# A twelve-block transformer kernel: small-head attention with heads in row groups of 32, masks moved to other engines

**Profiler page.** How to read it: one execution, slowest core, us unless ns; L and a number is a source line. 1 busy time by engine, 2 the same in 40 slices (tenths; PEclk the granted TensorE clock), 3 DMA queues, 4 the chain that set the end, 5 groups by cost and what they waited for, 6 DMA issues and landing times. The chain is left out here.

```text
span 1897.9 us, 21581 instructions
## 1 busy us (share of the span) xinstructions
PE 1598.9 (84%) x7245; PEld 995.8 (52%) x7245; DVE 1209.1 (64%) x2558; ACT 914.6 (48%) x1633; POOL 429.1 (23%) x362
## 2 busy tenths in 40 slices
PE   4888699996999999987946996978798988699787
PEld 2443377772444444456833554866575755344443
DVE  4664699994566666646564555647786967666344
ACT  2566377782344444423322663335565756266422
POOL 2221233320000000003221322214243432322110
PEclk8899799997999999998766998778989989799879
DMA  6000111101222333300013000001010000300000
GB/s 203 17 1 1 67 34 45 34 1 34 67 67 67 76 77 78 70 1 4 1 45 67 1 1 7 1 15 64 12 45 23 23 1 1 67 1 1 1 1 11
DMA packets 28562, 63.13 MB, mean 33 GB/s; under 512 B 6667, under 2 KB 9125, under 8 KB 27941
## 3 DMA queue, kind: packets, MB, share of 16 engines
q1 hardware_dynamic: 28021, 60.59, 11.7%
q10 hardware_dynamic: 432, 1.18, 0.3%
HBM read 26.62 MB, written 0.52 MB: 14 GB/s over the span
## 5 line engine op out<-in xcount | busy, mean ns | idle before, releaser
L1132 DVE TENSOR_REDUCE neg_max<-bank 128x1 f32<-128x512 f32 (+3 forms) x384 | 216.0, 618 | 146.0 <-PE bank L1035 90.8
L1196 ACT ACTIVATE probs<-bank 128x512 f32<-128x512 f32 (+3 forms) x384 | 192.5, 544 | 119.8 <-PE bank L1066 76.8
L1710 PE MATMUL bank<-operands,KS 128*128 128x512 f32 x768 | 224.4, 402 | 12.8 <-DVE operands L1750 12.7
L1750 DVE TENSOR_TENSOR operands<-att_feat,operands 128x512 fp32r<-128x512 f32 x256 | 224.1, 875 | 0.5
L1760 DVE TENSOR_TENSOR att_feat<-att_feat,bank 128x512 f32<-128x512 f32 x256 | 175.2, 685 | 49.0 <-ACT att_feat L1734 39.2
L1693 PE MATMUL bank<-QM,KS 128*128 128x512 f32 x512 | 205.5, 405 | 0.0
L1035 PE MATMUL bank<-KS,QM 96*128 96x512 f32 (+3 forms) x384 | 163.4, 476 | 43.7 <-ACT KS L1186 36.7
L1018 POOL TENSOR_SCALAR KS<-att_feat,consts 96x512 fp32r<-96x512 f32 x72 | 111.3, 1560 | 297.5 <-PE bank L1066 153.0
L1710 PEld LDWEIGHTS bank<-operands,KS 128*128 128x128 f32 x768 | 140.4, 188 | 57.9 <-DVE operands L1750 29.1
L1066 PE MATMUL bank<-QM,KS 128*128 128x512 f32 (+3 forms) x384 | 148.9, 421 | 24.4 <-ACT QM L1177 22.1
L1722 ACT CAST operands<-att_feat 128x512 fp32r<-128x512 f32 x256 | 156.8, 613 | 9.7 <-DVE att_feat L1760 9.6
(11 more groups left out here) (300 smaller groups left out, 2850.1 us busy)
## 6 DMA issues: line engine op xcount, KB each, us to landing
probs<-in_experts SPq DMA_DIRECT2D x32, 512.0 KB, 3.4
KS<-operands SPq DMA_DIRECT2D x96, 128.0 KB, 2.4
att_feat<-operands SPq DMA_DIRECT2D x63, 128.0 KB, 3.1
sel<-operands SPq DMA_DIRECT2D x48, 128.0 KB, 2.4
QM<-operands SPq DMA_DIRECT2D x24, 128.0 KB, 2.4
gate_parts<-operands SPq DMA_DIRECT2D x24, 128.0 KB, 2.4
weights<-in_weights SPq DMA_DIRECT2D x1, 2560.0 KB, 16.5
weights<-in_weights SPq DMA_DIRECT2D x1, 1992.0 KB, 7.3
```

The costliest lines, as they stand in the source:

```text
L1132: ins = dve.tensor_reduce(o, bank[:, MX_BANKS[n % NX], 0:keys], X_AXIS, ALU.max, negate=True)
L1196: act.activation(probs[:, kt % 2, j, lo:S], bank[:, ST_BANKS[m % NS], lo:S], ACT.Exp, scale=scale).then_inc(*exp_done.up())
L1710: ins = pe.matmul(bank[:, 6 + hf, :], weight_part(n, w)[:, fs], h_part[:, m % 4, x, :].bitcast(F32R), start=False, stop=(n == first + expe ...
L1750: dve.tensor_tensor(h_part[:, i % 4, 1, :].bitcast(F32R), h_buf[:, i % 3, :], h_part[:, i % 4, 0, :], ALU.subtract).then_inc(*lo_ok.up())
```

**Old kernel.**

| quantity | before |
|---|---|
| median of 3 runs | 1899.14 us |
| the profiled execution | 1899.66 us, span 1897.9 us, mean granted clock 0.904 |
| TensorE matmul busy | 1598.9 us (84%) |
| VectorE busy | 1209.1 us (64%) |
| ScalarE busy | 914.6 us (48%) |
| GpSimd busy | 429.1 us (23%) |
| first small-head attention, projection and units | about 23 to 178 us of the span |
| second (causal) | about 997 to 1131 us |
| third | about 1612 to 1778 us |

**Reference program.**

```python
x = layernorm(x + L0_attn(x))     # layernorm of x first, q, k, v with a bias
...
x = layernorm(x + L2_attn(x))     # rotary by position, causal
...
x = layernorm(x + L3_attn(x))     # rotary by head, q, k, v with a bias
...
# each of the three, 16 heads of 8 features:
score = einsum('bhqd,bhkd->bhqk', Q, K) / sqrt(8)
score = score - 1e10 * (1 - causal)        # L2_attn only
attn = einsum('bhqk,bhkd->bhqd', softmax(score), V)
out = merge_heads(attn) @ W_out
```

**Modification.**

- Projection and attention are one stage. Units go batch by batch, and the second batch is projected after the first maxima of unit 0 are issued.
- The stacked transfers and masked key copies are gone. A matmul with constant matrices spreads the parts of four heads, so that each head takes 24 rows of its own group of 32 partitions, and ScalarE copies the result from PSUM, queries and keys, once per unit. Maxima and scores are then matmuls over 32 partitions, one per head.
- The maxima enter the queries by matmuls that accumulate on a copy of the query rows, and ScalarE copies 128 x 512 values instead of 8 x 512.
- Two heads' scores fill two neighbouring banks, and one exponential covers both.
- Maxima run further ahead, the first six of unit 1 before the scores of unit 0. Two filler matmuls precede each maximum of the lead-in, one every eighth later.
- In the causal attention VectorE adds the mask in the instruction that takes the maximum. The score tiles get no mask; GpSimd sets the diagonal block of the exponentials to zero above the diagonal, and the value matmuls wait for it.
- The rotations use column-swapped weights (second attention) or weights folded on GpSimd in the norm stage before (third).
- Constants are loaded in three pieces, and some constant rows are set on GpSimd beside a norm stage instead of on VectorE in the ternary stage.

```diff
-    def attention_stage(scale, causal=False, guard=False):
...
+    def attention_stage(source, w_qkv, bq, bk, bv, turned=False, folded=False, causal=False, guard=False):
...
         NJ = 4
-        units = [(b, g) for g in range(4) for b in range(B)]
...
+        def stacked(u, n):
+            if n == 1:
+                return k_all[:, u, :]
+            tile, at = (sel_flat, u) if u < 4 else ((gate_parts, u - 4) if u < 6 else (x_lo, u - 6))
+            return tile[:, at * S:(at + 1) * S]
...
+        def max_tile(u, i):
+
+            q, j = divmod(i, NJ)
+            return q, (j + 2) % NJ
...
+                def expand(u):
+                    b, g = units[u]
+                    r = slice(32 * g, 32 * g + 32)
+                    s_free(("expand", u))
+                    for n in range(2):
+                        pe.wait_ge(*lo_done.at(2 * b + n + 1))
+                        to = bank[:, s_bank(("expand", u)) + n, :]
+                        pe.matmul(to, rows_of[n][0][r, :], his[n][r, tok(b)], start=True, stop=False)
+                        pe.matmul(to, rows_of[n][1][r, :], los[n][r, tok(b)], start=False, stop=True
+                                  ).then_inc(*ex_done.up())
+
+                def max_one(u, i, fillers=0):
+                    q, j = max_tile(u, i)
+                    if i == 0:
+                        pe.wait_ge(*stack_done.at(2 * u + 2))
+                    m_free(("max", u, i))
                     keys = (q + 1) * P if causal else S
-                    kr = slice(0, 96)
-                    ins = pe.matmul(bank[:, MX_BANKS[n % NX], 0:keys], query_op(u, j)[kr, q * P:(q + 1) * P],
-                                    key_op(u, j)[kr, 0:keys], start=True, stop=True)
-                    if causal:
-                        ins = pe.matmul(bank[:, MX_BANKS[n % NX], q * P:(q + 1) * P], identb[:, :], causal_s[:, :],
-                                        start=False, stop=True, skip_group_check=True)
+                    r = slice(32 * j, 32 * j + 32)
+                    to = m_bank(("max", u, i))
+                    for _ in range(fillers):
+                        keep_clock(pe, to)
+                    ins = pe.matmul(to[:, 0:keys], stacked(u, 0)[r, q * P:(q + 1) * P], stacked(u, 1)[r, 0:keys],
+                                    start=True, stop=True)
                     ins.then_inc(*mx_done.up())
...
-                def turn_maxima(u):
+                def place_maxima(u):
+
                     pe.wait_ge(*mp_done.at(u + 1))
-                    misc_free(pe, u - 1)
+                    s_free(("rows", u))
+                    if u == 0:
+                        pe.wait_ge(*late_used.at(2))
+                    at = s_bank(("rows", u))
+                    pe.matmul(bank[:, at, :], ident_r, stacked(u, 0), start=True, stop=False, skip_group_check=True)
                     for q in range(QT):
-                        ins = pe.transpose(bank[0:8, MISC, q * P:(q + 1) * P], max_parts[:, q, :].bitcast(F32), ident)
+                        ins = pe.matmul(bank[:, at, q * P:(q + 1) * P], max_flat[:, q, :], ident_r, start=False,
+                                        stop=True, skip_group_check=True)
                     ins.then_inc(*mt_done.up())
 
-                def scores(u, n):
-                    kt, j = divmod(n, NJ)
-                    m = u * NG + n
-                    if n == 0:
+                def scores(u, s):
+                    kt, jj = divmod(s, 2)
+                    if s == 0:
                         pe.wait_ge(*m_ready.at(u + 1))
-                    if m >= NS:
-                        pe.wait_ge(*exp_done.at(m - NS + 1))
+                    s_free(("scores", u, s))
                     lo = kt * P if causal else 0
-                    st = bank[:, ST_BANKS[m % NS], :]
-                    ins = pe.matmul(st[:, lo:S], key_op(u, j)[:, kt * P:(kt + 1) * P], query_op(u, j)[:, lo:S],
-                                    start=True, stop=True)
-                    if causal:
-                        ins = pe.matmul(st[:, lo:lo + P], identb[:, :], causal_st[:, :], start=False, stop=True,
-                                        skip_group_check=True)
+                    for a in range(2):
+                        j = 2 * jj + a
+                        r = slice(32 * j, 32 * j + 32)
+                        to = bank[:, s_bank(("scores", u, s)) + a, :]
+                        ins = pe.matmul(to[:, lo:S], stacked(u, 1)[r, kt * P:(kt + 1) * P], QM[r, u % 2, lo:S],
+                                        start=True, stop=True)
                     ins.then_inc(*st_done.up())
...
+                project_values(1)
+                for u in range(2):
+                    expand(u)
+                for i in range(3):
+                    max_one(0, i, 2)
+                pe.wait_ge(*stack_done.at(4 if turned else 2))
+                for n in range(2):
+                    for swapped in range(2 if turned else 1):
+                        project(1, n, swapped, late)
+                for i in range(3, NT_M):
+                    max_one(0, i, 2)
+                for i in range(2 * AHEAD):
+                    if i == 2:
+                        place_maxima(0)
+                    max_one(1, i, 2)
                 for u in range(NU):
-                    for n in range(NG):
-                        scores(u, n)
-                        if n % NJ == 1 and u * QT + n // NJ >= 1:
-                            values(*divmod(u * QT + n // NJ - 1, QT))
-                        if u + 1 < NU:
-                            for i in maxima_of(n):
-                                max_step(u + 1, i)
-                        if n == RESULT and u >= 1:
+                    for s in range(NS):
+                        scores(u, s)
+                        if s % 2 == 1 and u * QT + s // 2 >= 1:
+                            values(*divmod(u * QT + s // 2 - 1, QT))
+                        for v, i in maxima_of(u, s):
+                            max_one(v, i, i % 8 == 0)
+                        if s == TURN and u >= 1:
                             turn_result(u - 1)
-                        if n == FLUSH and u >= 1 and flush_of(u - 1):
+                        if s == EXPAND and u + 2 < NU:
+                            expand(u + 2)
+                        if s == FLUSH and u >= 1 and flush_of(u - 1):
                             flush(u - 1)
-                        if n == TURN and u + 1 < NU:
-                            turn_maxima(u + 1)
...
+                def rotate(b, n):
+                    f = feats[n][:, tok(b)]
+                    tmp = y_feat[:, tok((b + n) % 2)]
+                    sig = (proj, late)[b]
+                    dve.wait_ge(*sig.at(2 * n + 1))
+                    dve.tensor_tensor(f, feat_bank(n), K("l2_cos"), ALU.mult).then_inc(*step_sig.up())
+                    dve.wait_ge(*sig.at(2 * n + 2))
+                    step(dve.tensor_tensor(tmp, feat_bank(n, True), K("l2_sin"), ALU.mult))
+                    if b == 1:
+                        dve.sem_inc(*late_used.up())
+                    dve.tensor_tensor(f, f, tmp, ALU.add).then_inc(*turned_done.up())
...
+                def reduce_one(u, i):
+                    q, j = max_tile(u, i)
                     keys = (q + 1) * P if causal else S
-                    dve.wait_ge(*mx_done.at(n + 1))
-                    o = neg_max[:, q, j:j + 1]
-                    ins = dve.tensor_reduce(o, bank[:, MX_BANKS[n % NX], 0:keys], X_AXIS, ALU.max, negate=True)
-                    ins.then_inc(*mx_used.up())
-                    return ins
+                    dve.wait_ge(*mx_done.at(u * NT_M + i + 1))
+                    if causal:
+                        top, tile = neg_max[:, u % 2, q, j:j + 1], m_bank(("max", u, i))[:, 0:keys]
+                        dve.tensor_tensor_reduce(out=att_feat[:, 1 + m_at["max", u, i] % 3, 0:keys], in0=tile,
+                                                 in1=causal_row[:, S - keys:S], scale=1.0, scalar=-HUGE, op0=ALU.add,
+                                                 op1=ALU.max, accum_out=top).then_inc(*mx_used.up())
+                        return
+                    dve.tensor_reduce(neg_max[:, u % 2, q, j:j + 1], m_bank(("max", u, i))[:, 0:keys], X_AXIS, ALU.max,
+                                      negate=True).then_inc(*mx_used.up())
...
+                def copy_rows(u):
+                    at = s_bank(("expand", u))
+                    act.wait_ge(*ex_done.at(2 * u + 1))
+                    act.copy(stacked(u, 0), bank[:, at, :]).then_inc(*stack_done.up())
+                    act.wait_ge(*ex_done.at(2 * u + 2))
+                    act.activation(stacked(u, 1), bank[:, at + 1, :], ACT.Identity, bias=K("one_rows")
+                                   ).then_inc(*stack_done.up())
+
+                def query_rows(u):
                     act.wait_ge(*mt_done.at(u + 1))
```

(151 more changed lines are left out.)

403 lines of the change are left out of this document (217 added, 186 removed).

**Outcome.** Change in run time: +0.92%.

The changed kernel takes 1919.1 us, the median of 4 runs (1903.51 to 1944.23), against 1898.43 us (1895.84 to 1900.28) before: ratio 1.0092, 95% interval 1.0054 to 1.0131. It is about 1% slower, clear of the noise of this comparison though less than 2%, where 1775 us had been forecast. The spread is part of the result: the four runs of before lie within 4.4 us (two later sets of seven within 17 and 19 us), the four of the changed kernel over 41 us, and the slower ones have the lower mean granted clock (0.865 in the run of 1903.51 us, 0.853 and 0.855 in those of 1918.33 and 1919.87, 0.840 in that of 1944.23; 0.904 in the profile of before).

The account below looks back on a forecast made before the run. VectorE, or ScalarE beside it, was to bound the units at 12 us; savings of 36 (first attention), 32 (causal), 46 (third) and 6 (start and ternary stage), together 120 to 125 us, gave 1775 us, range 1735 to 1820.

Parts of the forecast that it names:

- the 120 to 125 us that were forecast: Whole kernel: savings of 36 us in the first attention, 32 causal, 46 third, 6 in the start and ternary stage.
- The way to the other side: Both wide stages: half clock, row groups not overlapping, each 110.0 us becomes about 215; kernel about 2035 us; slower 0.04.
- the rest, which was to save 45: In the half-clock case, everything outside the two wide stages: saves 45 us while those two stages lose 180.
- the 6 forecast: The start of the kernel and the ternary stage: together a saving of 6 us.

**Why the prediction was wrong.**

A unit below is one batch and four heads, of which an attention has eight; the lead-in is what comes before the first scores of an attention.

**The clock, the main cause.** The forecast took TensorE's clock to stay near full (0.98 in the units of the kernel before) when the contraction of its matmuls for maxima and scores shrinks from 96 or 128 rows to 32. That step failed: the profiled run has 0.50 for all or part of 15 of the 21 distances between units. The first attention has it from about 60 to 132 us, the causal one from about 1045 to the end but for one short rise, the third in stretches between 1648 and 1728 us. With the same instructions and waits but a contraction over 128 partitions, the clock is 1.00 in the units and the kernel takes 1820.05 us, where the changed kernel takes 1919.1 us. With every such matmul 32 rows wide and in one and the same group of 32 partitions, the clock is 0.50 in the units and the kernel takes 2074.65 us. (The outputs of these two kernels are not the reference's; their instructions and waits are the changed kernel's.) So it is the narrowness that loses the clock here, and not the overlap of the four groups.

The loss can be added up from the units of the profiled run: 3 units of the first attention take 68.4 us instead of 3 x 14.95, 6 of the causal one 104.6 us instead of 6 x 12.3, and 5 of the third, where the clock is at half for part of the time, 95.1 us instead of 5 x 14.95. That is 23.6 + 30.8 + 20.4 = 75 us, and 1903.5 - 75 = 1829 us is an estimate of what the change would take with its units at full clock, near the 1820 us measured with wide matmuls.

So the clock is not the whole miss. 1829 us saves about 70 of the 120 to 125 us that were forecast, and lies outside the range of 1735 to 1820 us too. By the same units, the first attention would have given 15 us and not 36, the causal one 15 and not 32, the third 24 and not 46. The two sections on the unit and the lead-in say where that part of the sum was too large.

The Trainium skill (TensorE: Matmul & The Clock Gate, Part 1: The HAM clock gate) has the clock rise after a stretch of busy TensorE and fall after an idle one. Read with the profile's busy time, this trace should by that rule have kept 1.00, and it does not agree: with all narrow matmuls in one group, 92 to 132 us is busy for 40.00 of 40.00 us at 0.50. The ends of matmuls are modelled in a profile, so its busy time is no measure of how full the array is, and it did not tell what the clock would be.

**The way to the other side had been named.** Half clock and no overlap together were priced at 2035 us, and the kernel coming out slower was given a chance of 0.04. The kernel with both took 2074.65 us. That the price came near is in part luck: the first and third attention lost 71 and 65 us and not 180 together, and the rest, which was to save 45, lost 50 us in the causal attention. The chance was the mistake. Filler matmuls in the norm stages of the kernel before, and a clock of 0.51 in the first of its lead-ins, were signs that the clock is in play, and a change that empties TensorE needed the clock's fall as a likely case. What occurred lies between, since the row groups do overlap (a unit at half clock takes 22.0 to 23.4 us with the heads in four groups and 26.8 to 28.2 with all in one) and the clock is at half for only part of the time.

**The unit at full clock.** The forecast had VectorE set the pace of a unit, or ScalarE beside it, and no longer TensorE: 12 us, from VectorE's 10.9 and ScalarE's 10.3, against "about 15" before. Measured on the distance of the same copies of the queries, a unit took 16.1 us before and 14.95 after, so the saving is 1.2 us and not 3; in the causal attention 13.9 became 12.3, a saving of 1.6, where 12.3 had been taken to become 9.5. Even at full clock VectorE waits 9.1 of 35 us for TensorE (140 to 175 us). One thing that keeps TensorE in the way can be seen: a narrow matmul does not follow a wide one without a gap. In the lead-in, two fillers (matmuls whose results nobody reads) of 128 rows and one maximum of 32 (start us, duration us; PEld is the weight load):

```profile
37.13 0.11 PEld L381 LDWEIGHTS bank<-identb 128*128 128x128 bf16 x2 [0.24 <-DVE neg_max L1176]
37.13 0.61 PE L381 MATMUL bank<-identb 128*128 128x512 bf16 x2
...
37.67 0.18 PEld L1021 LDWEIGHTS bank<-KS,sel 32*128 32x128 f32 x1 [0.42 <-issue]
37.67 0.49 PE L1021 MATMUL bank<-KS,sel 32*128 32x512 f32 x1
38.09 0.11 PEld L381 LDWEIGHTS bank<-identb 128*128 128x128 bf16 x2 [0.24 <-DVE neg_max L1176]
```

The same in the kernel whose maxima contract over 128 partitions:

```profile
37.51 0.11 PEld L381 LDWEIGHTS bank<-identb 128*128 128x128 bf16 x2 [0.25 <-issue]
37.52 0.60 PE L381 MATMUL bank<-identb 128*128 128x512 bf16 x2
37.74 0.19 PEld L1021 LDWEIGHTS bank<-KS,sel 128*128 128x128 f32 x1
37.77 0.58 PE L1021 MATMUL bank<-KS,sel 128*128 128x512 f32 x1
38.19 0.12 PEld L381 LDWEIGHTS bank<-identb 128*128 128x128 bf16 x2 [0.26 <-issue]
```

The cycle is 0.96 us with the narrow maximum and 0.68 with the wide one. The narrow one's weights are loaded only 0.54 us after the fillers start, the wide one's after 0.23 us, under the second filler. In a unit the value matmuls have 128 rows and the maxima and scores 32, so this change of shape comes again and again. Its price there was not measured by itself, and that it is why the overlap brings little is not shown; what is shown is that the units with narrow matmuls (14.95 us) are only 0.8 us shorter than those with 128 rows and no overlap (15.76 us).

**The lead-in.** Scores were to start 10 us sooner, and still sooner in the third attention. From the first projection to the first copy of the queries with the maxima, the first attention takes 28.3 us instead of 31.3, the second 34.4 instead of 35.5, the third 27.4 instead of 38.9. The transfers are gone as forecast, but with two fillers before it each maximum now has a cycle of 0.96 us where VectorE needs 0.62. With a contraction over 128 partitions and the same fillers, the first attention's lead-in is 23.6 us, at the same clock of 1.00. Without those fillers in the narrow kernel the first copy came 5.1 us sooner, and the kernel took 1902.61 us (1862.93 to 1917.61), a range that overlaps the changed one's.

**What held.** The masks on the other engines cost no time that shows. GpSimd's select, which sets the exponentials above the diagonal to zero, takes 409 ns of an engine that waits. VectorE's maximum with the mask added takes 488 ns on average over the causal attention, as the plain one did before (487), and each is now followed by 83 ns in which its result is read out, 10.6 us in all; but VectorE waits 66.9 us for TensorE there. GpSimd from 1030 to 1160 us:

```profile
L1322 POOL TENSOR_SCALAR_AFFINE_SELECT probs<-probs 128x256 f32<-128x256 f32 x64 | 26.1, 409 | 145.3 <-ACT probs L1275 145.2
```

VectorE, the whole kernel (only the causal attention has these):

```profile
L1172 DVE CUSTOM_DVE_ANT_0 att_feat<-bank,o_sums 128x128 f32<-128x128 f32 (+3 forms) x128 | 57.3, 488 | 67.6 <-PE bank L1021 66.9
```

VectorE, 1030 to 1043 us:

```profile
L1172 DVE DVE_READ_ACCUMULATOR2_ANT neg_max<- 128x1 f32 x19 | 1.6, 83 | 0.0
```

The stretches between the attentions gave back 8.2 and 9.3 us, more than the 6 forecast; in the ternary stage 4.8 us of it can be seen (from the copy of its weights to its norm stage, 7.8 instead of 12.6 us). Where the rest came from was not followed.

**What stays open.** What in a 32-row matmul the clock misses was not isolated. The few rows in use are one candidate; the gap at every change between narrow and wide is another, and no run has the one without the other. Nor is it known why the clock sometimes returns in mid-attention (at 132 us in the profile, without any change in the work). One filler before every maximum lost the clock again (0.54 from 92 to 132 us, 1992.61 us), where one before every second held it through the first attention (1868.67 us); the number of fillers alone does not tell what the clock will be. Part of the 1992.61 us is not the clock but the fillers' own time: a unit at 1.00 took 19.2 us with sixteen and 15.3 with eight.

**What to carry to other kernels.**

When a change makes TensorE's matmuls fewer, shorter or narrower, write down first what each stage takes at half clock, and give that case a real chance: here 15 us units became 23. To find out, keep every instruction and widen only the contraction, whatever the outputs become; if the time falls, the clock was the loss and not the schedule. Price the full-clock case from measured distances too: "about 15" us was 16.1, and two other engines' busy times did not bound the unit while TensorE still did. If wide operands can be had free, a contraction over 128 partitions may be worth more than four that overlap (units of 15.8 us at a clock that holds, against 14.95 at one that did not). The kernel before has wide operands and the right outputs, at the price of transfers and masked copies; no kernel here has the new schedule, wide operands and the right outputs at once. A filler between narrow matmuls costs more than the 0.23 us that it takes among wide ones: about 0.5 us each, from eight to sixteen a unit.

**What the runs showed of the hardware.**

- TensorE's granted clock sat at 0.50 while the profile showed it busy for 40.00 of 40.00 us (92 to 132 us), with the maxima and scores as 32-row matmuls; with 128-row matmuls in their places it sat at 1.00 at 39.44 of 40.
- The same work in the same kernel ran at either level: units of the first attention took 22.97 us at 0.50 and 14.95 at 1.00, with 81 matmuls in either.
- Two 128-row fillers and a 32-row maximum took 0.96 us at full clock, with a 128-row maximum 0.68; the narrow one's weight load started 0.54 us after the fillers and not 0.23.
- An exponential over two banks (128 x 1024) took 1.01 us of ScalarE's busy time (27.4 us for 27), two of 512 columns 1.10 us (68.5 us for 125).
- One filler of 128 rows before each 32-row maximum made a cycle of 0.75 us at full clock and 1.27 us at half.
